# Ten sparse sums on one core: GpSimd splits the next rows, ScalarE stores a hop's last rows

### What is the reference?

```
def step(f, _):
    msg = f[src] * edge_weight[:, None]
    agg = segment_sum(msg, dst, num_segments=n)
    f = 0.9 * agg + 0.1 * feat_0
out, _ = scan(step, feat, None, length=10)
```

### What was edited?

DVE's `split_next` in the turns of the groups is gone; it stays for group 24 in the next hop. POOL does the same two subtractions: `split_rest` after the low part of batch 4, `split_low` after that of batch 5. The three additions move to batches 1, 2 and 3, one each. In the first group of a hop POOL's indirect gather, with its wait for the two stores, comes after the low part of batch 3 and no longer after that of batch 2. The late store is issued from ACT, right after ACT's move of LATE, ahead of its casts of batch 3, and no longer from SP.

```diff
                         for b in range(NBATCH):
                             fetch(h * NGRP + 1, 1, b)
-                            if h and b == 0:
-                                store(h, FIRST_TILE[LATE], NB, NGRP)
...
                             if enters and b == 3:
                                 move(h - 1, LATE, NGRP)
+                                act.wait_ge(ov_in, 16 * h * NGRP)
+                                act.sem_inc(move_seen, 1)
+                                act.dma_start(table_v[:, FIRST_TILE[LATE]:NB, :], accD[:, FIRST_TILE[LATE]:NB, :]).then_inc(x_stored, 16)
...
+                    def split_rest(g, d):
+                        cols = bass.ds(d * (QB4 * D), QB4 * D)
+                        pool.wait_ge(added_up, g * 3 + 6)
+                        pool.sem_inc(split_seen, 1)
+                        nc.gpsimd.tensor_tensor(next_rest[:, cols], accD_raw[:, cols], acc_top[:, cols], ALU.subtract).then_inc(next_resting, 1)
+
+                    def split_low(g, d):
+                        cols = bass.ds(d * (QB4 * D), QB4 * D)
+                        pool.wait_ge(next_resting, g + 1)
+                        pool.sem_inc(split_seen, 1)
+                        nc.gpsimd.tensor_tensor(next_low[:, cols], next_rest[:, cols], next_top[:, cols], ALU.subtract).then_inc(next_split, 1)
...
-                            if b == (2 if opens else 0):
+                            if b == (3 if opens else 0):
                                 gather_overflow(g, h if opens else 0)
-                            if not opens and b == 2:
-                                if h:
-                                    pool.wait_ge(x_moved, NBATCH * h)
-                                    pool.sem_inc(add_seen, 1)
-                                    pool.wait_ge(rest_moved, NBATCH * h)
-                                    pool.sem_inc(add_seen, 1)
-                                add_up(g - 1, d - 1, 0)
-                            if not opens and b == 3:
-                                add_up(g - 1, d - 1, 1)
-                                add_up(g - 1, d - 1, 2)
+                            if not opens and b == 1 and h:
+                                pool.wait_ge(x_moved, NBATCH * h)
+                                pool.sem_inc(add_seen, 1)
+                                pool.wait_ge(rest_moved, NBATCH * h)
+                                pool.sem_inc(add_seen, 1)
+                            if not opens and 1 <= b <= 3:
+                                add_up(g - 1, d - 1, b - 1)
+                            if not opens and h + 1 < hops and b == 4:
+                                split_rest(g - 1, d - 1)
+                            if not opens and h + 1 < hops and b == 5:
+                                split_low(g - 1, d - 1)
...
-                        if h + 1 < hops and (not isinstance(d, int) or d > 0):
-                            split_next(g - 1, d - 1)
```

More of the change, by code:

```diff
@@ L1200, in spmm @@
                 local(f"mul_{n}") for n in ("x_rest", "x_ready", "x_stored", "x_moved", "rest_moved", "next_rest", "next_split"))
-            last_added, added_up, add_seen, top_seen, top_done, slot_seen, ov_seen, g_seen, ov_picked, g_done, s_done, m_done, r_done, lo_done, evac, ov_done, move_seen = (
-                local(f"mul_{n}") for n in ("last_added", "added_up", "add_seen", "top_seen", "top_done", "slot_seen", "overflow_seen", "gather_seen", "overflow_picked", "gathered", "scattered", "weighted", "rest", "low", "evacuated", "overflow", "move_seen"))
+            last_added, added_up, add_seen, top_seen, top_done, slot_seen, ov_seen, g_seen, ov_picked, g_done, s_done, m_done, r_done, lo_done, evac, ov_done, move_seen, split_seen = (
+                local(f"mul_{n}") for n in ("last_added", "added_up", "add_seen", "top_seen", "top_done", "slot_seen", "overflow_seen", "gather_seen", "overflow_picked", "gathered", "scattered", "weighted", "rest", "low", "evacuated", "overflow", "move_seen", "split_seen"))
             ring_in = [local(f"mul_ring_in{b}") for b in range(NBATCH)]
@@ L1447, in spmm @@
             clear([x_resting, x_ready, x_stored, x_moved, rest_moved, next_resting, next_split, last_added, added_up, add_seen, top_seen, top_done, slot_seen,
-                   ov_seen, g_seen, ov_picked, g_done, s_done, m_done, r_done, lo_done, evac, ov_done, move_seen, *ring_in], [ov_in])
+                   ov_seen, g_seen, ov_picked, g_done, s_done, m_done, r_done, lo_done, evac, ov_done, split_seen, move_seen, *ring_in], [ov_in])
             held.close()
```

### What did one profiled run look like?

How to read it: one execution, slowest core, us unless ns; L and a number is a source line. 1 busy time by engine, 2 the same in 40 slices (tenths; PEclk the granted TensorE clock), 3 DMA queues, 4 the chain that set the end, 5 groups by cost and what they waited for, 6 DMA issues and landing times. The chain is left out here.

```text
span 9276.8 us, 553347 instructions
## 1 busy us (share of the span) xinstructions
PE 7757.2 (84%) x229013; PEld 6502.3 (70%) x229013; DVE 6897.0 (74%) x13595; ACT 4054.9 (44%) x8996; POOL 5377.3 (58%) x5457
## 2 busy tenths in 40 slices
PE   4957757799999999999999999598999998598595
PEld 4956657788888888888888889344445444387494
DVE  6789878888888888888888888544444444586487
ACT  1249979733334333333333334244444444333142
POOL 2510000277777777777777777477777777375074
PEclk9999955699999999999999999799999999798597
DMA  5300055699999999999999999533323333196195
GB/s 83 97 24 0 0 182 223 241 302 304 304 302 304 301 300 301 301 302 303 303 300 302 304 302 317 157 78 77 78 77 79 80 77 77 41 312 214 60 323 165
DMA packets 573286, 1832.00 MB, mean 197 GB/s; under 512 B 215134, under 2 KB 276598, under 8 KB 571518
## 3 DMA queue, kind: packets, MB, share of 16 engines
q1 hardware_dynamic: 494078, 1777.39, 57.3%
q0 software_dynamic: 59776, 46.03, 4.2%
q10 hardware_dynamic: 19328, 7.36, 0.5%
HBM read 1667.65 MB, written 157.79 MB: 197 GB/s over the span
## 5 line engine op out<-in xcount | busy, mean ns | idle before, releaser
L1316 POOL TENSOR_TENSOR arena<-arena 128x768 bf16<-128x768 f32 (+2 forms) x1800 | 2746.0, 1526 | 1141.6 <-DVE arena L1386 1137.5
L1269 ACT CAST arena<-banks 128x384 bf16<-128x384 f32 (+1 forms) x3600 | 1745.6, 490 | 3002.9 <-DVE banks L1382 3000.2
L1418 PE MATMUL banks<-arena 128*128 128x48 bf16 x58800 | 2464.3, 183 | 4.3 <-issue 4.3
L1418 PEld LDWEIGHTS banks<-arena 128*128 128x128 fp8e4 x58800 | 2312.1, 95 | 47.1 <-issue 44.5
L1430 PE MATMUL banks<-arena 32*128 32x144 bf16 x118800 | 2203.3, 223 | 72.0 <-POOL arena L1316 52.4
L1418 PE MATMUL banks<-xc,arena 128*128 128x48 bf16 x24500 | 2029.5, 184 | 278.8 <-DVE arena L1386 231.6
L1418 PEld LDWEIGHTS banks<-xc,arena 128*128 128x128 fp8e4 x24500 | 1877.9, 95 | 410.6 <-issue 268.0
L1386 DVE TENSOR_TENSOR arena<-banks,arena 128x384 f32<-128x384 f32 (+1 forms) x3600 | 1925.0, 567 | 273.9 <-ACT arena L1269 129.8
L1382 DVE TENSOR_TENSOR banks<-banks,wslot 128x384 f32<-128x384 f32 (+1 forms) x3600 | 1872.9, 566 | 176.8 <-PE banks L1418 154.3
L1430 PEld LDWEIGHTS banks<-arena 32*128 32x128 bf16 x118800 | 1868.0, 93 | 166.5 <-POOL arena L1316 46.1
L1687 POOL DMA_INDIRECT f<-node_table,idx x1568 | 1564.4, 998 | 558.1 <-issue 467.8
(11 more groups left out here) (363 smaller groups left out, 10597.0 us busy)
## 6 DMA issues: line engine op xcount, KB each, us to landing
arena<-onehots SPq DMA_DIRECT2D x1200, 768.0 KB, 4.6
arena<-onehots SPq DMA_DIRECT2D x300, 864.0 KB, 4.8
arena<-onehots SPq DMA_DIRECT2D x300, 800.0 KB, 4.4
arena<-in_dst SPq DMA_DIRECT2D x195, 512.0 KB
onehots<-arena SPq DMA_DIRECT2D x100, 768.0 KB, 3.2
arena<-key_rows SPq DMA_DIRECT2D x196, 196.0 KB
f<-node_table,idx POOLq DMA_INDIRECT x1568
onehots<-arena SPq DMA_DIRECT2D x25, 864.0 KB, 3.5
```

The source lines that it names most:

```text
L1269: nc.scalar.copy(mp_high[:, b % 3, tiles, :], bank).then_inc(top_done, 1)
L1316: nc.gpsimd.tensor_tensor(mp_low[:, b % 3, 0:NTILE[b], :], mp_rest[:, b % 3, 0:NTILE[b], :], mp_mid[:, b % 3, 0:NTILE[b], :], ALU.subtract ...
L1418: m = nc.tensor.matmul(to, hot[:, i * P:(i + 1) * P], x_part, start=c == 0, stop=c == 2)
```

### What were the times without the change?

| | |
|---|---|
| time, median of 3 runs | 9277.12 us (9276.87 to 9287.62) |
| the profiled execution | 9278.54 us, its span 9276.8 us |
| busy, share of the span | PE 84%, PE weight load 70%, DVE 74%, POOL 58%, ACT 44% |
| DMA | 1832 MB, mean 197 GB/s, 303 GB/s in most slices of the stream |
| the ten hops | from about 1778 to 5867 us of the span |

### What did the forecast say?

PE bounds the stream, plus one DVE wait in each group of hops 1 to 9. Gains of 154 us (splits) and 18 us (openings), 172 us off 9278.54, gave 9106.5, with the runs' median 1.4 under: 9105 us, range 9078 to 9160.

### Did it help?

The edit saved 1.6% of the run time.

The changed kernel takes 9125.18 us (median of 4 runs, 9117.12 to 9135.43) where the kernel before takes 9277.0 us. The ratio is 0.9835 (95% interval 0.9818 to 0.9852): faster by 1.65%, 152 us. A second series of the same kernel, changed_again, gave 9124.18 us (median of 5) and the same ratio, 0.9835 (0.9822 to 0.9848). The forecast was 9105 us, a gain of 172 us, with a range of 9078 to 9160: the time lies in the range, 20 us above the forecast.

A forecast was written before the change was run, and what follows sets the result against it.

The forecast's parts named there:

- part 1: Hops 1 to 9: without DVE's splits, groups run at hop 10's 15.365 us instead of 16.08; gain 154 us.
- 359.0 us for a hop: Forecast length of hop 4's stretch without openings on PE, at hop 10's pace, against 376.09 us before.
- What DVE saves inside that piece is lost to this wait: Hop's end, early store to next hop's gather of batch 2: PE waits for a transfer, so DVE's saving counts nothing.
- Part 2: POOL, beside batches 4 and 5: two splits of 0.6 us each fit its idle time; cost nothing, also at 1.46 us.
- The reserve of 1.8 us: POOL beside batch 5: `split_low` becomes visible only above 0.71 + 1.10 = 1.8 us.
- Part 3: Nine hop openings: reordered low part of batch 3 and late store on ACT gain 1.0 us each, 18 us in all.
- the indirect gather starts as late as before: Hop opening, reorder: gather's start unchanged, yet PE scatters batch 5 up to 1.4 us sooner; 1.0 us taken.
- at most 4.5 us: Most a whole opening can give back: PE's 3.47 us wait and the slow matmuls; used for the range's lower edge.
- POOL behind in part: Rival: POOL leaves batch 0 or 1 late by 0.4 us a group, 83 us, so 9188 us; chance 0.07.
- the unchanged pace: Rival: a hop's pace doesn't depend on where the splits are; only openings gain, 9259 us; chance 0.03.
- the POOL bound: Rival: at batches 5, 0 and 1, splits of 2.0 us each make POOL the bound, 9383 us; chance 0.04.
- The lost openings: Rival: late transfers make each opening lose 2 us instead of gaining 2, 9141 us; inside the forecast's range (0.82).

The follow-up runs named there:

- sp_b2: The changed kernel with the late store back on SP and the indirect gather back after batch 2, so only splits and additions differ from the kernel before: 9121.9 us.
- again2: The changed kernel with two more subtractions of the same 192 columns on POOL right after `split_low`, into a scratch buffer: 9143.2 us.
- again4: The changed kernel with four more subtractions of the same 192 columns on POOL right after `split_low`, into a scratch buffer: 9487.1 us.
- open_only: The kernel before with only the late store on ACT and the indirect gather after batch 3; DVE still splits: 9281.6 us.
- act_b2: The changed kernel with POOL's indirect gather of a hop's first group back after the low part of batch 2, late store still on ACT: 9092.4 us.
- early_act: act_b2 with the early store of 1968 KB also issued by ACT, in a hop's last group ahead of batch 4: 9100.2 us.

### Why was the prediction right, and where its parts were not?

**The bound, and part 1** (splits leave DVE, 154 us): right in mechanism and size. Hop 10 was a fair control: 15.36 us a group against 15.365. The stretch gave 165.9 us. Of the 12 us over the forecast, 5.2 are hop 4 of the profiled execution, whose groups took 15.14 us (below); 4.3 are three stalls of 1.2 to 1.8 us in hops 5, 6 and 8 of the execution before, of which the one after has only 0.8 us in hop 5; the rest is my 359.0 us for a hop, 358.7 in the end. So most of these 12 us are luck. In sp_b2, which has no such short hop, the stretch gave 160.4 us, and its time confirms the term: 157 us.

**"What DVE saves inside that piece is lost to this wait"**: right, and a little more was lost. PE's wait for the fetch behind the early store grew from 3.03 to 4.91 us in hop 4, and the piece as a whole from 13.7 to 14.1 us on the mean, so that this cost 3.9 us where I had put nothing.

**Part 2** (splits on POOL, nothing): right. 0.51 us each where I took 0.6 and kept 1.46 as the far end. The reserve of 1.8 us fits again2 and again4 to within 0.3 us.

**Part 3** (openings, 18 us): wrong, the step that failed, though the time still fell into the range. The nine openings cost 3.4 us more instead, and open_only shows the same as a time, 2.9 us more within the noise. The prediction gave each of the two edits 1.0 us in an opening, 9 us, and added them. The store on ACT gave 30 or 19 us, more than that, and the reorder cost 22 or 33 us: its term had the wrong sign. Two things were missed. The first: "the indirect gather starts as late as before" was meant as given by the store; but with the store faster, the low part of batch 3 became what POOL waits on, since it ends some 10.4 us after the gather of batch 2, when the store had landed 3 us earlier. T fell by 0.7 us, near the 1.0 that I took for the store; 3.4 us were to be had (act_b2). The second: once PE goes on in the gap, SP's fetches run beside the indirect transfer, and L rose from 3.5 to 4.9 us. That is the 1.0 us which the reorder was to give, and more. The rest of an opening shrank by 0.3 us, so that one opening cost 0.4 us more. I had written of those fetches only that their slots come free later. The slow matmuls only moved: in eight of nine openings of the changed kernel the scatter of batch 5 took 1.72 to 2.23 us. And my "at most 4.5 us" for an opening is 0.5 more than its rows give, 3.47 + (1.73 - 1.18) = 4.02 us.

**The total.** Part 3 was 21 us too high, the piece at a hop's end cost 3.9 us and the first group of hop 1 2.2, while part 1 brought 12 us more than forecast, most of it by chance. So the miss is 20 us and not some 30; the range held because part 1 is nine tenths of the sum.

**The store's queue.** In the DMA records of hop 4 before, the late store's first packet starts 3.7 us after its issue, behind a fetch; in the changed kernel 0.8 us after. That is worth 30 us in act_b2 over sp_b2. It agrees with the Trainium skill ("DMA: Bandwidth & Descriptors", section "Queues, rings and completion order"), by which each DMA engine alternates between queues. By the same page (section "Issuing engines are not separate DMA queues") a second issuer saves only issue time, which the prediction weighed against this edit. That is not borne out for this store of 384 KB; the one of 1968 KB in early_act agrees with it (13.7 us against 13.9).

**Rivals.** POOL behind in part, the unchanged pace and the POOL bound did not come; again4 shows the last one's mechanism at its stated place. The unchanged pace is refuted twice: sp_b2 moves only the splits and the additions and has the whole gain, open_only leaves them and has none. The lost openings (9141 us) came in small, 0.4 us each instead of 2: 9125.

### What carries over to other kernels?

If one stage of the trace runs the same loop without the work that a change moves, it is a control: take the gain from there and not from busy times. When a wait in a queue is moved behind other work, compute when that work ends under the faster release too: one of two edits can cost what the other gains, and only the two-by-two of them shows it. And ask of a stalled engine what it holds back; here PE's stall kept new fetches from being issued beside the one small transfer that everything waited for.

### What did the runs show of the hardware?

The turn of PE's loop is not one number. The same loop pauses 0.48 us in nearly all hops, but 0.26 us for the whole of hop 4 in the profiled execution of the changed kernel, of hop 3 in changed_again and of hop 6 in again2. In the first two that hop is 5 us shorter. PE's first matmul after the turn, in hop 4 and then in hop 6 of the changed kernel:

```profile
3187.11 0.18 PE L1430 MATMUL banks<-xc,arena 128*128 128x48 bf16 x1 [0.26 <-issue]
...
3944.42 0.18 PE L1430 MATMUL banks<-xc,arena 128*128 128x48 bf16 x1 [0.48 <-issue]
```

What picks the one or the other was not found. In hops 1 to 9 of the kernel before it could not be seen, under DVE's wait of 1.05 us.

ACT issued the store at 2972.78 us, while its two casts of batch 2 (2972.13 to 2973.07) were still running, and ahead of its copy of LATE at 2972.97, which stands before it in the program. So this issue waited for its semaphores and not for the engine's earlier arithmetic; act_b2 shows the same order, 2966.97 against 2967.16 us.
